# A graph layer on one core: atoms, edge attributes and indices laid out as columns by the host

**Profiler page.** The page is one execution under the profiler, slowest core; times in us unless marked ns, Lnnn a source line. Parts: engine busy times, 40 slices in busy tenths (PEclk is TensorE's granted clock), DMA queues, the critical chain, the costliest instruction groups (busy, mean ns, idle before and its releaser), DMA issues.

```text
span 2242.6 us, 39245 instructions
## 1 busy us (share of the span) xinstructions
PE 2022.8 (90%) x9695; PEld 1262.9 (56%) x9695; DVE 1722.4 (77%) x4320; ACT 1968.1 (88%) x3734; POOL 1699.9 (76%) x1847
## 2 busy tenths in 40 slices
PE   4667999999970399999999999999999999999997
PEld 4666998999970144444444444444444444444443
DVE  3555998999960288888888888888888888888887
ACT  3555998999950399999999999999999999999997
POOL 7762777777656456678888888888888888888887
PEclk9878999999985699999999999999999999999999
DMA  8999998999963223323343444333434443333332
GB/s 329 390 401 350 263 264 235 262 265 259 261 153 27 53 94 112 112 97 112 138 150 140 150 150 148 125 126 134 150 140 150 150 148 125 129 135 145 140 150 76
DMA packets 140617, 388.93 MB, mean 173 GB/s; under 512 B 18651, under 2 KB 52167, under 8 KB 135415
## 3 DMA queue, kind: packets, MB, share of 16 engines
q1 hardware_dynamic: 97367, 319.28, 39.7%
q0 software_dynamic: 34496, 25.72, 8.0%
q10 hardware_dynamic: 8672, 42.93, 4.9%
HBM read 228.70 MB, written 159.15 MB: 173 GB/s over the span
## 4 chain that ended last, share of the span: by engine, by line
ACT 43%; issue 15%; PE 3%; POOL 3%; DMA 1%; ACTq 1%; DVE 0%; POOLq 0%; SPq 0%; DVEq 0%
ACT e L700 25%; ACT t L711 17%; PE ps L1256 2%; DMA xi_nat<-atom_layer_results 1%; POOL z L545 1%; PE ps L1265 1%; PE ps L1238 1%; ACTq L698 1%; POOL rstd L534 0%; POOL message_sums L491 0%; POOL x_ring L508 0%; POOL xj_nat L524 0%; POOL x_ring L515 0%; DVE ug L968 0%; ACTq L715 0%
## 5 line engine op out<-in xcount | busy, mean ns | idle before, releaser
L1256 PE MATMUL ps<-ug,w 128*128 128x512 f32 x2352 | 1145.8, 609 | 13.4 <-DVE ug L968 0.8
L968 DVE SCALAR_TENSOR_TENSOR ug<-t,ps 128x512 f32<-128x512 f32 x1176 | 771.8, 683 | 297.4 <-ACT t L711 283.5
L700 ACT ACTIVATE e<-ps 128x512 f32<-128x512 f32 x1372 | 782.3, 620 | 114.2 <-PE ps L1238 112.4
L1256 PEld LDWEIGHTS ps<-ug,w 128*128 128x128 f32 x2352 | 397.2, 189 | 569.1 <-DVE ug L968 478.8
L711 ACT ACTIVATE t<-e,expb 128x512 f32<-128x512 f32 x686 | 511.2, 753 | 1.6
L711 ACT ACTIVATE t<-e 128x512 f32<-128x512 f32 x686 | 449.3, 655 | 1.6
L491 POOL DMA_INDIRECT message_sums<-comb,rows x196 | 311.5, 1589 | 151.7 <-issue 148.6
L545 POOL TENSOR_SCALAR z<-z,rstd,shift 128x128 f32<-128x128 f32 x768 | 331.2, 448 | 20.3 <-POOL shift L540 20.3
L508 POOL TENSOR_TENSOR x_ring<-x_ring,u 128x1024 f32<-128x1024 f32 x98 | 230.5, 2380 | 93.5 <-DMA x_ring<-in_x_dram 93.5
L524 POOL TENSOR_TENSOR xj_nat<-xj_nat,xi_nat 128x1024 f32<-128x1024 f32 x78 | 184.7, 2368 | 143.6 <-DMA xi_nat<-atom_layer_results 143.6
L515 POOL TENSOR_TENSOR x_ring<-x_ring,brow 128x1024 f32<-128x1024 f32 x98 | 230.9, 2385 | 0.0
(11 more groups left out here) (128 smaller groups left out, 2498.5 us busy)
## 6 DMA issues: line engine op xcount, KB each, us to landing
x_ring<-in_x_dram SPq DMA_DIRECT2D x196, 512.0 KB, 5.9
xj_nat<-message_sums SPq DMA_DIRECT2D x98, 512.0 KB, 4.0
out_dram<-z SPq DMA_DIRECT2D x96, 512.0 KB, 2.6
message_sums<-start_rows ACTq DMA_DIRECT2D x40, 1024.0 KB
atom_layer_results<-z SPq DMA_DIRECT2D x78, 512.0 KB, 3.7
xi_nat<-atom_layer_results SPq DMA_DIRECT2D x78, 512.0 KB, 5.7
srow<-source_rows SPq DMA_DIRECT2D x49, 256.0 KB
message_sums<-z SPq DMA_DIRECT2D x20, 512.0 KB, 24.3
```

Source lines behind the costliest of these rows:

```text
L700: nc.scalar.activation(e[:, q, h * HALF:(h + 1) * HALF], ps[:, bank(s, q) + h, :], ACT.Exp, **kw).then_inc(s_exp, 1)
L968: nc.vector.scalar_tensor_tensor(out=target[:, q, half], in0=t[:, q, half], scalar=CAP, in1=ps[:, lo + h, :], op0=ALU.min, op1=ALU.max).th ...
L1256: nc.tensor.matmul(ps[:, bank(s, q) + h, :], w, ug[:, q, h * HALF:(h + 1) * HALF], start=bool(s % 2) and apart(s, q, h), stop=True, skip_g ...
```

**Timings so far.**

| what | value |
|---|---|
| median of 3 runs | 2241.67 us |
| profiled execution | 2244.39 us, span 2242.6 us |
| PE, matrix multiplication | 2022.8 us busy, 90% of the span |
| ACT, ScalarE | 1968.1 us, 88% |
| DVE, VectorE | 1722.4 us, 77% |
| POOL, GpSimd | 1699.9 us, 76% |
| DMA | 388.93 MB, mean 173 GB/s |

**Reference program.**

```python
def ssp(x): return jax.nn.softplus(x) - LN2
xa = ssp(x)
g = rbf @ W_k2f                       # rbf: 25000 x 64
xi = ssp(xa @ W_i + b_i)
xj_feat = ssp(xa @ W_j + b_j)
pxj = g * xj_feat[idx_j]              # idx_j = dst
xj = segment_sum(pxj, idx_i, n_atoms) # idx_i = src
m = xi + xj
for l in range(3):
    y = ssp(m)
    m = m + (ssp(y @ W_res1[l] + b_res1[l]) @ W_res2[l] + b_res2[l])
m = ssp(m)
out = layernorm(x + u * x + (m @ W_out + b_out))
```

**Modification.** The host lays out the atoms by columns (`x_cols`), the edge attributes by columns (`attr_cols`), the indices with the edge on the partition (`src_cols`, `dst_cols`), and the source indices by rows in 16 copies (`src_rows`). The kernel loads them as they are. The transposes of atoms, attributes and indices on TensorE, the casts and copies of their results on VectorE, and the store of source rows to DRAM are gone; ScalarE's exponential and VectorE's cap read the atoms from SBUF, and a slot of the atom ring is reloaded behind VectorE's cap. `x` itself is still read by the gathers and by the second part.

```diff
-            first_x(0, 0)
-            sp.wait_ge(s_pad, 1)
-            for c, dram in enumerate((dst, src)):
-                sp.dma_start(irow[0:EGROUPS - 1, c, :], dram[0:full].rearrange("(g e) -> g e", e=EG)).then_inc(s_idx, 16)
-                sp.dma_start(irow[EGROUPS - 1:EGROUPS, c, 0:TAIL],
-                             dram[full:E].rearrange("(o e) -> o e", o=1)).then_inc(s_idx, 16)
+            sp.dma_start(dst_i[:, :, 0:EGROUPS], dst_cols).then_inc(s_dst, 16)
+            first_x(0, 0)
+            sp.dma_start(src_i[:, :, 0:EGROUPS], src_cols).then_inc(s_idx, 16)
             first_x(0, 1)
-            load_attr(0)
-            load_attr(1)
+            for g in range(2):
+                load_attr(g)
+                load_srow(g)
...
             def load_attr(g):
-                n = 128 if g < EGROUPS - 1 else TAILP
-                sp.dma_start(attr[0:n, g % 2, :], edge_attr[g * EG:g * EG + n * ET, :]
-                             .rearrange("(p j) c -> p (j c)", j=ET)).then_inc(s_la[g % 2], 16)
+                sp.dma_start(attrT[:, g % 2, :], attr_cols[:, g, :]).then_inc(s_la[g % 2], 16)
...
             def first_x(g, q):
-                base = g * PAIR if g < PAIRS - 1 else LAST
-                sp.dma_start(x_ring[:, 2 * (g % 2) + q, :, :], x[base + q * GROUP:base + (q + 1) * GROUP, :]
-                             .rearrange("(p j) f -> p j f", j=TILES)).then_inc(s_xl[2 * (g % 2) + q], 16)
+                sp.dma_start(x_ring[:, 2 * (g % 2) + q, :, :].rearrange("p j f -> p (j f)"),
+                             x_cols[:, g, q, :]).then_inc(s_xl[2 * (g % 2) + q], 16)
...
             def next_x(g, q):
-                sp.wait_ge(s_X, UNITS * (g - 2) + 2 * q + 2)
+                sp.wait_ge(s_XU, UNITS * (g - 2) + 2 * q + 2)
                 first_x(g, q)
             def next_edges(g):
-                sp.wait_ge(s_aT, g - 1)
+                sp.wait_ge(s_G, g - 1)
                 load_attr(g)
                 sp.wait_ge(s_same, g - 1)
                 load_srow(g)
-            sp.wait_ge(s_cdve, 1)
-            sp.dma_start(src_rows, irow_f[0:EGROUPS, 1, :, :].rearrange("g j p -> g (j p)").unsqueeze(1)
-                         .to_broadcast((EGROUPS, COPIES, EG))).then_inc(s_scr, 16)
-            sp.wait_ge(s_scr, 16)
-            load_srow(0)
-            load_srow(1)
...
-            nc.gpsimd.memset(wk[:, :, :], 0.0)
-            nc.gpsimd.memset(irow[:, 0, :], 0)
-            nc.gpsimd.memset(irow[:, 1, :], N).then_inc(s_pad, 1)
+            nc.gpsimd.memset(wk[:, :, :], 0.0).then_inc(s_pad, 1)
...
-            pool.wait_ge(s_cdve, 2)
+            pool.wait_ge(s_dst, 16)
...
-                act.wait_ge(s_X, v + 1)
+                slot = 2 * (g % 2) + u // 2
+                if b == 0:
+                    act.wait_ge(s_xl[slot], 16 * (g // 2 + 1))
...
-                nc.scalar.activation(e[:, 0, b * HALF:(b + 1) * HALF], ps[:, 4 + b, :], ACT.Exp).then_inc(s_XE, 1)
+                nc.scalar.activation(e[:, 0, b * HALF:(b + 1) * HALF], x_unit(slot, b), ACT.Exp).then_inc(s_XE, 1)
...
-            dve.wait_ge(s_idx, 64)
-            for c in range(2):
-                last = nc.vector.tensor_copy(irow_f[0:EGROUPS, c, :, :],
-                                             irow[0:EGROUPS, c, :].rearrange("g (p j) -> g j p", j=ET))
-            last.then_inc(s_cdve, 1)
-            dve.wait_ge(s_iT, 1)
-            nc.vector.tensor_copy(dst_i[:, :, 0:EGROUPS], transposed(0)).then_inc(s_cdve, 1)
-            nc.vector.tensor_copy(src_f[:, :, 0:EGROUPS], transposed(1)).then_inc(s_cdve, 1)
+            dve.wait_ge(s_idx, 16)
+            nc.vector.tensor_copy(src_f[:, :, 0:EGROUPS], src_i[:, :, 0:EGROUPS]).then_inc(s_cdve, 1)
...
-                                                       in1=ps[:, 4 + b, :], op0=ALU.min,
+                                                       in1=x_unit(2 * (g % 2) + u // 2, b), op0=ALU.min,
...
-                            dve.wait_ge(s_aT, m + 1)
-                            if m > 0:
-                                dve.wait_ge(s_G, m)
-                            nc.vector.tensor_copy(attrT[:, :], ps[:, 2, 0:EG // 2]).then_inc(s_aTs, 1)
                             dve.wait_ge(s_la[pm], 32 * (m // 2 + 1))
...
-            def atoms0(g, u):
-                v, b = UNITS * g + u, u % 2
-                slot = 2 * (g % 2) + u // 2
-                if b == 0:
-                    pe.wait_ge(s_xl[slot], 16 * (g // 2 + 1))
-                if v >= 2:
-                    pe.wait_ge(s_XU, v - 1)
-                for j in range(4):
-                    last = nc.tensor.transpose(ps[:, 4 + b, j * 128:(j + 1) * 128],
-                                               x_ring[:, slot, 4 * b + j, :], ident[:, :])
-                last.then_inc(s_X, 1)
...
-                    if mid and u == 0:
+                    if mid and u == 1:
+                        if m == 0:
+                            pe.wait_ge(s_w, NW)
                         pe.wait_ge(s_la[pm], 32 * (m // 2 + 1))
                         if m > 0:
                             pe.wait_ge(s_px, m)
                         for j in range(ET // 2):
-                            last = nc.tensor.transpose(ps[:, 2, j * 128:(j + 1) * 128],
-                                                       attr[:, pm, j * 2 * K:(j + 1) * 2 * K],
-                                                       ident[:, :])
-                        last.then_inc(s_aT, 1)
...
-                                                    attrT[:, j * 128:(j + 1) * 128],
+                                                    attrT[:, pm, j * 128:(j + 1) * 128],
```

```diff
+        def x_unit(slot, b):
+            return x_ring[:, slot, 4 * b:4 * b + 4, :].rearrange("p j f -> p (j f)")
...
-        irow = sb("irow", [64, 2, EG], i32)
-        irow_f = sb("irow_f", [64, 2, ET, 128])
+        src_i = sb("src_i", [128, ET, 64], i32)
...
-        attr = sb("attr", [128, 2, ET * K])
-        srow = sb("srow", [128, 2, EG])
+        srow = sb("srow", [128, 2, EG], i32)
...
-        attrT = sb("attrT", [2 * K, EG // 2])
+        attrT = sb("attrT", [2 * K, 2, EG // 2])
```

More of the change, by code:

```diff
@@ L31, with gnn_kernel @@
 EPS = 1e-5
-def gnn_kernel(nc, x, src, dst, edge_attr, w_k2f, w_i, b_i, w_j, b_j, w_res1, b_res1, w_res2, b_res2,
+def gnn_kernel(nc, x, x_cols, src_rows, src_cols, dst_cols, attr_cols, w_k2f, w_i, b_i, w_j, b_j, w_res1, b_res1, w_res2, b_res2,
                w_out, b_out, u, out):
@@ L43, in gnn_kernel @@
     N = x.shape[0]
-    E, K = edge_attr.shape
+    K = attr_cols.shape[0] // 2
     NRES = w_res1.shape[0]
@@ L56, in gnn_kernel @@
     UNITS = PAIR // HALF
-    EG = 512
+    EGROUPS, COPIES, EG = src_rows.shape
     ET = EG // 128
[L62 to L65, removed]
+    assert EG == 512 and EGROUPS <= 64 and EGROUPS == PAIRS
     GATHERED = 22
@@ L68, in gnn_kernel @@
     AHEAD = 32
-    COPIES = 16
     DUMP = N + 1
@@ L82, in gnn_kernel @@
     acc_chunks = acc[DIRECT * PAIR:ACC_ROWS, :].rearrange("(p r) f -> p (r f)", p=128)
-    src_rows = nc.dram_tensor("source_rows", (EGROUPS, COPIES, EG), fp32, kind="Internal").ap()
     ctx = ExitStack()
@@ L180, in gnn_kernel @@
         s_xl = [sem(f"x_loaded_{i}") for i in range(4)]
+        s_dst = sem("gather_targets_loaded")
         s_idx = sem("indices_loaded")
@@ L183, in gnn_kernel @@
         s_const = sem("constants_made")
-        s_iT = sem("indices_transposed")
         s_cdve = sem("constants_dve")
@@ L197, in gnn_kernel @@
         s_filled = sem("table_filled")
-        s_scr = sem("source_rows_stored")
         s_ga = [sem(f"gathered_{i}") for i in range(GATHERED)]
@@ L203, in gnn_kernel @@
         s_xT = sem("edge_xT")
-        s_aT = sem("edge_attrT")
-        s_aTs = sem("edge_attrT_sbuf")
         s_ex = sem("edge_exp")
@@ L220, in gnn_kernel @@
         s_sc = sem("scattered")
-        s_X = sem("x_transposed")
         s_XE = sem("x_exp_ready")
@@ L297, in _ @@
         def _(sp):
-            full = (EGROUPS - 1) * EG
             def load_attr(g):
-                n = 128 if g < EGROUPS - 1 else TAILP
-                sp.dma_start(attr[0:n, g % 2, :], edge_attr[g * EG:g * EG + n * ET, :]
-                             .rearrange("(p j) c -> p (j c)", j=ET)).then_inc(s_la[g % 2], 16)
+                sp.dma_start(attrT[:, g % 2, :], attr_cols[:, g, :]).then_inc(s_la[g % 2], 16)
             def load_srow(g):
@@ L384, in _ @@
             store_xi(g, 1)
-            sp.wait_ge(s_X, UNITS * (PAIRS - 1))
+            sp.wait_ge(s_XU, UNITS * (PAIRS - 1))
             for q in range(2):
@@ L768, in _ @@
         def _(dve):
-            dve.wait_ge(s_idx, 64)
-            for c in range(2):
-                last = nc.vector.tensor_copy(irow_f[0:EGROUPS, c, :, :],
-                                             irow[0:EGROUPS, c, :].rearrange("g (p j) -> g j p", j=ET))
-            last.then_inc(s_cdve, 1)
-            dve.wait_ge(s_iT, 1)
-            def transposed(c):
```

(37 more changed lines are left out.)

**Predicted.** GpSimd's scatters were taken to end the first part, their start waiting on the DMA-bound table fill and first ten pairs' stores. 2241.7 - 8 (earlier start) - 3 (more scatters with idle queues) = 2231 us, range 2219 to 2242.

**Effect.** The kernel now needs 1.6% more time.

| what | before | after |
|---|---|---|
| median | 2242.8 us (4 runs) | 2281.55 us (2279.69 to 2286.22, 4 runs) |
| ratio to before, 95% interval | | 1.0163 (1.0135 to 1.0190) |
| span of the profiled execution | 2242.6 us | 2279.6 us |
| first scatter, last scatter starts | 220.5, 756.7 us | 209.7, 791.1 us |
| from the last scatter's start to the end | 1485.9 us | 1488.5 us |

The change made the kernel slower by 1.6%. The last lines of the table are the whole account of the spans: the scatters begin 10.8 us earlier, their chain from first to last takes 581.4 us instead of 536.2, 45.2 us more, and the second part adds 2.6 us; -10.8 + 45.2 + 2.6 = 37.0 us.

The account below looks back on a forecast made before the run.

Parts of the forecast that it names:

- The scatters start earlier: Ahead of the first scatter: no source-row store (4 us), first gather and transpose 4 to 5 us sooner; together about 8 us.
- moves the end: First part: the scatters' start, behind the DMA-bound table fill and first ten pairs' stores, sets its end; about 8 us gained.
- TensorE's transposes are not what ends the first part: Edge steps: removing TensorE work shortens mostly idle time; at most 7%, about 30 us, all ahead of the scatters' end.
- Steps that end sooner leave more scatters with idle queues: End of the first part: more scatters run with idle queues after the steps end, perhaps 3 us gained.
- The way to the other side: Scatters beside faster steps: landings 0.4 us longer per group, 49 groups, 20 us against 8 gained, 2253 us; slower given 0.09.

**Why the prediction was wrong.**

The main cause of the loss is a wait that the change moved, not work that it removed. In each of the 49 steps of the first part SyncE loads atoms and stores results, 512 KB each, and GpSimd adds the messages of a step to the table in a group of four scatters. The reload of a slot of the atom ring used to be released by TensorE's transpose, and is now released by VectorE's cap; a store, whose result VectorE writes just ahead of that cap, stands right behind the load in SyncE's order. Load and store left SyncE's queue 3.3 to 3.5 us apart, and now leave 0.4 us apart. A group of four scatters can start only when the group before has landed, and the idle time ahead of the scatters between 250 and 600 us grew from 73.1 to 99.7 us, so that 108 scatters left in this time instead of 122. Moving this wait alone, with that in front of the attributes' load, in the kernel before, with all its transposes, took it to 2278.3 us, ratio 1.0152 (1.0106 to 1.0198), against 1.0163 for the whole change; issuing loads and stores by turns in the kernel after took it to 2254.2 us, ratio 1.0044, with the idle time at 74.9 us.

The prediction was 2231 us, by 8 us from an earlier start of the scatters and 3 us from a shorter overlap of steps and scatters. Point by point:

- **The scatters start earlier, about 8 us: this came as forecast.** The first scatter started at 209.7 us instead of 220.5, 10.8 us earlier. It waited for the last store of the first ten pairs, as was said, which left at 201.6 us instead of 213.3. The first gather came 5.3 us and the first transpose of gathered rows 7.2 us earlier; 4 to 5 was predicted. How the 10.8 us divide between the missing store of source rows and the earlier gathers no run shows. That the start alone "moves the end" was wrong: the length of the scatters' chain moved it more, by 45.2 us.
- **TensorE's transposes are not what ends the first part: right.** Idle room on TensorE gained nothing in the end: the steps run at 10.2 us instead of 11.0, ScalarE being full (50.0 of 50 us), and are then held back. A step's messages wait in one of 16 slots until they are scattered; with the scatters slower, VectorE waited for a slot (19.7 us in ten waits), and the steps ended at 651.7 us, where they had ended at 652.6.
- **"Steps that end sooner leave more scatters with idle queues", 3 us gained: this step failed.** The sum kept the groups beside the steps at their old time. They took 12.9 us instead of 11.4 over the first 33, 50 us more, and 13.7 instead of 11.6 over the first twenty. When the last store of results was issued, no sooner than before, 35 groups had started instead of 39. The groups that were left for idle queues took 9.7 us each; that part of the step was right, and over the rest of the chain it gave back 5 us.
- **The way to the other side, each landing 0.4 us longer by faster steps and 2253 us, was named, with the lesser trigger and too small.** The wait between groups grew from 4.1 to 5.3 us over the first 33, 1.2 us, and an issue of four from 7.3 to 7.6 us. The faster steps are only the second cause: slowing TensorE again, by as many transposes that nobody reads, brought about 5 us by the ratios with load and store paired (2275.4 us, the intervals overlap), and about 13 us with them by turns (2237.4 us after 2254.2). What the prediction left out is the line of the diff that swaps the semaphore in front of the load.

How the pairing works, as far as the runs show: the bytes stay the same, 62 loads and 62 stores of 512 KB in 350 us in the kernel before with and without the late release, but the store lands after 6.6 us instead of 3.7, behind a load issued 0.4 us earlier. SyncE's issue times alone took the idle time ahead of GpSimd's scatters from 73.1 to 95.2 us. The Trainium skill states in "DMA: Bandwidth & Descriptors", section "Issuing engines are not separate DMA queues", that transfers begun by any engine run on the same 16 DMA engines and interleave. The traces agree. The timelines also show which groups pay. In the kernel after, between 250 and 600 us, a group whose issue ended up to 2 us behind that of a store waited 6.7 us on average for the next group's start (8 groups), and the others 5.0 us (19). With the late release alone in the kernel before it is 6.7 us (7 groups) against 4.6 (21); in the kernel before, without pairs, 4.5 us (7) against 3.9 (23). So a group that ends right behind a pair waits longer on average. That its scatters then queue behind the pair's 1 MB is the natural reading; no run followed single packets, so this last step is argued, not shown.

A strided layout is not the cause: with every load a contiguous block, 2281.3 us, ratio 1.0164 (1.0134 to 1.0194). With ten slots instead of sixteen, so that the steps cannot run ahead, the kernel took 2258.5 us, about 21 us less than the kernel after by the ratios: 10 groups are left at the last store instead of 14, and steps and scatters go at 12 us together. The pace of the steps matters with the pairing in place too, once they are slowed this far.

**What to carry to other kernels.**

When a change removes work from an engine, look at which waits hung on that work: a buffer released by the removed instruction is now released by another, and a transfer moves with it, here onto the very moment of a second one. Look also for a serial chain of small transfers that each wait for their landing: here it was sensitive to how large transfers were grouped beside it, at equal bytes, and issuing loads and stores by turns gave back 27 us. And where such a chain ends a phase, producers that run faster than the chain need not shorten the phase: here steps of 10.2 us instead of 11.0 ended no sooner, and left 14 groups behind them instead of 10.

**What was not expected of the hardware.**

Grouping alone changes landings a good deal: in the median a store of 512 KB landed after 5.7 to 6.7 us in the kernels with load and store 0.4 us apart, and after 3.7 to 4.8 us in those with 1.7 us or more between them; with turns of load and store in the kernel after, the loads fell from 5.6 to 4.4 us too. A DMA share of 1.0 did not mean that nothing was to be gained: the share from 250 to 300 us was 1.00 in the kernel after and 0.99 with transfers by turns, and the latter was 27 us faster.
